# A two-layer graph convolution with routed experts: layer 2's product moved into layer 1's rounds

## What was changed

Layer 2's product for block d-1 is made inside round d of layer 1: ScalarE scales the summed block, TensorE turns it behind the round's first batch, ScalarE cuts it (relu) in the second, TensorE multiplies by W2 in the third, ScalarE makes the self-loop's share (stored to HBM by SyncE) and the high half, and VectorE makes the low half between the two `values` of the round. The scales of both layers come from bounds by the norms of the weights, so no maximum over the products is waited for in layer 2; layer 1's halves are made in portions between the first buckets. The second halves lie where the sums lay, so w1 and most of w3 load during layer 2, w2's first three chunks go where the sums lay, and SyncE and ScalarE pad the lists with four plain transfers each.

```diff
 PE, rounds():
                     aggregate(q, BATCHES * d + q, d, dr)
+                    if q == 0 and not first:
+                        turn_agg(d - 1, 1 - dr)
+                    if q == 2 and not first:
+                        agg_times(d - 1, 1 - dr)
                     if bucket and q < 5:
                         prefix(d + 2, (0, 1, 2, 4, 5)[q])
+            def turn_agg(b, r):
+                pe.wait_ge(agg_scaled, b + 1)
+                for k in range(KC):
+                    mm = nc.tensor.transpose(psT_now[r][:, k], z_now[:, k * P:(k + 1) * P], ident[:])
+                mm.then_inc(agg_turned, 1)
+            def agg_times(b, r):
+                pe.wait_ge(agg_cut, b + 1)
+                pe.wait_ge(parts2_made, b + 1)
+                for k in range(KC):
+                    mm = nc.tensor.matmul(psM_now[r], zT_now[:, k], gw[:, 1, k], start=k == 0, stop=k == KC - 1)
+                mm.then_inc(agg_times_w, 1)
 ACT, block_cells():
                     take_cells(d, q + 1, (dr + q + 1) % 2, first)
+                    if q == 0 and not first:
+                        scale_agg(d - 1)
+                    if q == 1 and not first:
+                        cut_agg(d - 1, 1 - dr)
+                    if q == 3 and not first:
+                        keep_product(d - 1, 1 - dr, stores)
                     if q == 3 and slots_of_next:
                         keep_slots(d + 1, 1 - dr, first)
+            def scale_agg(b):
+                gate(act, sums_taken, b + 3)
+                gate(act, agg_turned, b + 1)
+                nc.scalar.activation(z_now, acc_block(b), ACT.Copy, scale=dis_unscaled[:, bass.ds(b, 1)]).then_inc(agg_scaled, 1)
+            def keep_product(b, r, stores):
+                gate(act, agg_times_w, b + 2)
...
+                nc.scalar.activation(rest_now[r], psM_now[r], ACT.Copy, scale=rest_scale[:, bass.ds(b, 1)]).then_inc(rest_made, 1)
+                nc.scalar.activation(half2(0, b), psM_now[r], ACT.Copy, scale=scale2[:, bass.ds(b, 1)]).then_inc(high2_made, 1)
 DVE, block_hots():
                 cell_hots(d, dr, 1, 1)
                 if not first:
                     take_sums(d - 1, 1 - dr)
+                    scale_rest(d - 1)
                 if slots_of_next:
                     slot_hots(d + 1, 0)
...
                     cell_hots(d + 1, 1 - dr, 0, 0)
+                if not first:
+                    low2(d - 1, 1 - dr)
                 if bucket:
                     values(d + 2, 1)
+            def low2(b, r):
+                gate(dve, high2_made, b + 1)
+                v.scalar_tensor_tensor(half2(1, b), psM_now[r], scale2[:, bass.ds(b, 1)], half2(0, b), ALU.mult, ALU.subtract).then_inc(parts2_made, 1)
 SP, before the tiles, and the same on ACT with fill(act, 1):
-            for k in range(KC):
-                sp.dma_start(w13[:, 0, k], w1_src[:, k]).then_inc(w13_loaded, 16)
...
+            for c in range(W2_KEPT):
+                sp.dma_start(w2_rows(c), w2_src[:, c]).then_inc(w2_loaded, 16)
+            sp.wait_ge(fill_ready, 1)
+            fill(sp, 0)
 POOL:
-            for e in range(NE):
-                pool.indirect_dma_start(out=lists, out_offset=bass.IndirectOffsetOnAxis(ap=ering_i[:, 0, e:e + 1], axis=0),
-                                        in_=yb[:, e % 2], in_offset=None).then_inc(yb_written[e % 2], 16)
```

More of the change, by code:

```diff
@@ L443, in build @@
         gates_now = sem("gates_now")
-        out_stored = sem("out_stored")
+        out_stored = [sem(f"out_stored{r}") for r in range(ZR)]
         def held_at(b):
@@ L492, in _ @@
             sp.dma_start(rw[:], router.rearrange("(k p) e -> p k e", p=P)).then_inc(weights_loaded, 16)
[L494 to L497, removed]
+            for r in range(2):
+                sp.sem_inc(rest_stored[r], 16)
             left_regs = [sp.alloc_register(f"sp_left{q}") for q in range(2)]
@@ L515, in _ @@
                     sp.dma_start(kept_rows(BATCHES * d + q), cells[q].rearrange("p t n -> p (t n)")).then_inc(cells_stored[q], 16)
[L516 to L521 removed]
+                    if q == 5 and not first:
+                        store_rest(d - 1, 1 - dr)
@@ new lines, in _ @@
+            store_cells(0, 0, first=True)
+            with sp.Fori(0, (NB - 1) // 2, 1) as i:
+                store_cells(2 * i + 1, 1)
+                store_cells(2 * i + 2, 0)
+            store_rest(NB - 1, (NB - 1) % 2)
+            with if_left(sp, left_regs):
+                for r in range(2):
+                    sp.wait_ge(rest_stored[r], 16 * (rests(r) + 1))
+                sp.dma_start(gr_i[0:GP, :], dst_spans).then_inc(left_moved, 16)
+                sp.wait_ge(left_phase, 1)
+                sp.dma_start(bounds_dram.rearrange("(p q) c -> p (q c)", q=GQ), gbo[0:GP, :]).then_inc(left_moved, 16)
+                sp.wait_ge(left_moved, 32)
+                sp.dma_start(bounds, bounds_dram.rearrange("(a g) c -> a (g c)", a=1)).then_inc(left_moved, 16)
+                sp.wait_ge(parts_made, NBLK)
@@ L546, in _ @@
             for r in range(2):
+                sp.wait_ge(rest_stored[r], 16 * (rests(r) + 1))
+            for r in range(2):
+                fetch_rest(r, r, first=True)
                 fetch_x(r, r, first=True)
             fetch_block(1)
+            w1_src = w1.rearrange("(k p) n -> p k n", p=P)
             w3_src = w3.rearrange("(k p) n -> p k n", p=P)
@@ L613, in _ @@
             left_regs = [pool.alloc_register(f"pool_left{q}") for q in range(2)]
-            for layer in range(2):
-                pool.wait_ge(cells_used, BATCHES + NB * BATCHES)
-                with if_left(pool, left_regs):
+            with if_left(pool, left_regs):
+                for layer in range(2):
                     for r in range(2):
@@ new lines, in _, with in_turn @@
+            for r in range(2):
+                normal(1 - r, 1 + r)
+                turned(r, r)
+            junk = xg.rearrange("p r d -> p (r d)")
+            for n, of in enumerate((gw[:, 0].rearrange("p k n -> p (k n)"), gw[:, 1].rearrange("p k n -> p (k n)"), b1col[:])):
+                nc.scalar.activation(junk[:, 0:of.shape[1]], of, ACT.Square, accum_out=squares_of_w[:, n:n + 1]).then_inc(weights_squared, 1)
+                act.wait_ge(weights_squared, n + 1)
+            def in_turn(i, last=False):
+                for r in range(2):
+                    if not (last and r == 1):
+                        normal(1 - r, 2 * i + (r + 3))
+                    turned(r, 2 * i + (r + 2))
+                    product_of(r, 2 * i + r)
+                    squares(r, 2 * i + r)
@@ new lines, in _, with keep_prefix @@
+            with act.Fori(0, NBLK // 2 - 2, 1) as i:
+                in_turn(i)
+            in_turn(NBLK // 2 - 2, last=True)
+            for r in range(2):
+                product_of(r, NBLK - 2 + r)
+                squares(r, NBLK - 2 + r)
+            act.wait_ge(norms_summed, 1)
+            nc.scalar.activation(norms_of_w[:], psNorms, ACT.Sqrt).then_inc(norms_rooted, 1)
+            root(2, dis_hl[0:HI, 0:LO], count_row[0:HI, :])
+            def keep_prefix(b, c, first=False):
+                gate(act, prefix_made, CHUNKS * b + (c + 1))
+                if c == 0 and not first:
+                    gate(act, hits_made, b)
+                nc.scalar.activation(near[:, c, :, 0:NB].rearrange("p g s t -> p g t s"), psPrefix.rearrange("p (g t) s -> p g t s", t=2),
+                                     ACT.Relu).then_inc(prefix_kept, 1)
@@ new lines, in keep_slots, with highs @@
+            def keep_slots(b, par, first=False):
+                gate(act, slots_summed, 3 * b + 3)
+                if not first:
+                    gate(act, cell_hots_made, UNITS * b - UNITS)
+                nc.scalar.copy(slots[:, par], psSlot)
+                nc.scalar.copy(loops[:, bass.ds(b, 1)], psSlot[:, 0, NB:SC]).then_inc(slots_kept, 1)
+            def highs(first, count):
+                for b in range(first, first + count):
+                    nc.scalar.activation(parts[:, 0, b], acc[:, b], ACT.Copy, scale=row_scale[:, b:b + 1]).then_inc(high_made, 1)
@@ new lines, in _, with take_cells @@
+            act.wait_ge(scale_made, 1)
+            highs(0, 2)
+            for c in range(CHUNKS):
+                keep_prefix(0, c, first=True)
+                highs(2 + 2 * c, 2)
+            highs(14, 8)
+            keep_slots(0, 0, first=True)
+            for c in range(CHUNKS):
+                highs(22 + 4 * c, 4)
+                keep_prefix(1, c)
+            highs(46, NBLK - 46)
+            act.wait_ge(top_spread, 1)
+            root(3, limits[:, 3:4], psScale)
+            def take_cells(d, q, r, first):
+                n = BATCHES * d + q
+                gate(act, cells_counted, n + 3)
+                if not first:
+                    gate(act, cells_stored[q], d * 16)
+                    gate(act, cells_used, n + 1)
```

(308 more changed lines are left out.)

922 lines of the change are left out of this document (342 added, 580 removed).

## What the kernel has to compute

```python
def conv(z, W, b):
    h = z @ W
    msg = h[src] * norm[:, None]          # norm = dis[src] * dis[dst]
    return segment_sum(msg, dst, n) + b
z = relu(conv(layernorm(x), W1, b1))       # layer 1
z = conv(z, W2, b2)                        # layer 2
x = x + z / max(norm(z), 1e-12)
flat = layernorm(x)                        # router, top 2 of 8 experts
x = x + sum over the two experts of gate * (silu(flat @ w1) * (flat @ w3)) @ w2
```

## Baseline

| what | before |
|---|---|
| time, median of 3 runs | 2990.11 us (2989.14 to 2997.02) |
| profiled execution: its time, its span | 2996.9 us, 2994.8 us |
| busy share of the span: TensorE, VectorE, ScalarE | 89%, 56%, 32% |
| mean granted TensorE clock | 0.961 |
| halves made before the rounds | 245.2 to 274.7 us |
| one round of layer 1 (one VectorE instruction to the same one a round later) | 615.25 to 637.26 us, 22.0 us |
| 225 to 1300 us: TensorE, VectorE, ScalarE busy | 967.6, 841.3, 496.5 us of 1075 |
| first tile of the experts' loop on TensorE | 2114.3 us |

### Its profile

The page is one execution under the profiler, slowest core; times in us unless marked ns, Lnnn a source line. Parts: engine busy times, 40 slices in busy tenths (PEclk is TensorE's granted clock), DMA queues, the critical chain, the costliest instruction groups (busy, mean ns, idle before and its releaser), DMA issues.

```text
span 2994.8 us, 68822 instructions
## 1 busy us (share of the span) xinstructions
PE 2673.9 (89%) x21976; PEld 2163.4 (72%) x21977; DVE 1679.4 (56%) x3568; ACT 959.7 (32%) x1868; POOL 270.0 (9%) x218
## 2 busy tenths in 40 slices
PE   3873999999999999998599999994799999999998
PEld 2862777777777777776498888883577777777776
DVE  9986787787887877875523333334233333333333
ACT  1544444444444444446411111111122222222221
POOL 0000000000000000000001022214011121111112
PEclk9995999999999999999799999996899999999999
DMA  3000211111111111111166576666222122212221
GB/s 117 0 1 10 75 74 70 74 74 70 74 71 73 74 70 74 74 74 47 47 178 187 170 216 196 184 183 228 57 32 32 31 32 34 32 31 32 33 32 25
DMA packets 163866, 238.37 MB, mean 80 GB/s; under 512 B 19867, under 2 KB 159420, under 8 KB 163056
## 3 DMA queue, kind: packets, MB, share of 16 engines
q1 hardware_dynamic: 136026, 203.50, 21.3%
q0 software_dynamic: 20736, 27.32, 5.3%
q10 hardware_dynamic: 7020, 6.40, 0.6%
HBM read 124.74 MB, written 113.06 MB: 79 GB/s over the span
## 4 chain that ended last, share of the span: by engine, by line
PE 66%; DVE 12%; issue 10%; DVEq 2%; DMA 1%; ACT 1%; POOL 1%; ACTq 0%; SPq 0%; POOLq 0%
PE ps L989 24%; PE ps L1143 16%; PE ps L1160 9%; PE ps L960 3%; PE ps L972 3%; PE ps L1152 2%; DVE late L1491 2%; PE ps L950 2%; DVE late L1403 2%; DVE hid L1397 2%; DVE late L1414 2%; DVE late L1432 2%; PE ps L944 1%; PE ps L932 1%; PE ps L904 1%
## 5 line engine op out<-in xcount | busy, mean ns | idle before, releaser
L989 PE MATMUL ps<-w 128*128 128x256 f16 x9604 | 1136.8, 275 | 39.6 <-DVE tick L1655 32.0
L989 PEld LDWEIGHTS ps<-w 128*128 128x128 f16 x9604 | 930.9, 99 | 157.3 <-issue 38.4
L1143 PE MATMUL ps<-w,tiles 128*128 x1696 | 507.8, 452 | 2.9 <-DVE hid L1837 2.2
L1491 DVE TENSOR_TENSOR late<-late,w 128x1792 bf16<-128x1792 bf16 (+1 forms) x392 | 381.6, 986 | 129.9 <-PE ps L972 122.6
L1143 PEld LDWEIGHTS ps<-w,tiles 128*128 128x128 f32 x1696 | 322.1, 190 | 156.2 <-issue 5.6
L764 ACT CAST w<-ps 128x896 f16<-128x896 f32 x343 | 310.7, 906 | 153.5 <-PE ps L972 146.2
L732 ACT ACTIVATE tiles<-ps 128x392 bf16<-128x392 f32 x294 | 186.0, 633 | 456.8 <-PE ps L950 448.8
L1160 PE MATMUL ps<-late,hid 114*128 x1272 | 298.5, 384 | 3.5 <-DVE tiles L1865 3.5
L1837 DVE TENSOR_TENSOR hid<-hid,ps 128x684 f32<-128x684 f32 x106 | 91.9, 867 | 329.9 <-PE ps L1152 293.8
L634 POOL DMA_INDIRECT expert_lists<-late,pos_i x98 | 96.9, 989 | 1987.5 <-PE ps L989 1629.4
L1160 PEld LDWEIGHTS ps<-late,hid 114*128 114x128 f32 x1272 | 232.9, 190 | 35.5 <-issue 4.1
(11 more groups left out here) (231 smaller groups left out, 2624.2 us busy)
## 6 DMA issues: line engine op xcount, KB each, us to landing
cells<-w SPq DMA_DIRECT2D x343, 224.0 KB, 1.9
w<-cells SPq DMA_DIRECT2D x343, 224.0 KB, 3.2
tiles<-expert_lists SPq DMA_DIRECT2D x106, 130.0 KB, 2.1
w<-in_w SPq DMA_DIRECT2D x3, 2736.0 KB, 15.5
acc<-in_x SPq DMA_DIRECT2D x1, 6144.0 KB
late<-in_x SPq DMA_DIRECT2D x48, 128.0 KB, 2.1
out_rows<-acc ACTq DMA_DIRECT2D x48, 128.0 KB
late<-in_w SPq DMA_DIRECT2D x24, 114.0 KB
```

What stands on the lines that cost most here:

```text
L989: mm = nc.tensor.matmul(psSum[dr], cells[q][:, c], parts[:, part, q * CELLS + c], start=q == 0 and c == 0 and part == 0, stop=q == BATCHES ...
L1143: mm = nc.tensor.matmul(ps[:, 2 * a + c, 0:HH], xT[:, r, k], w13[:, a, k, bass.ds(e * HP + c * HH, HH)], start=k == 0, stop=k == KC - 1)
L1491: ins = v.tensor_tensor(cell_hot[u % 2][a][:, 0:cells_of // 2], at.unsqueeze(2).to_broadcast([P, cells_of // 2, P, 2]), pair_numbers.unsqu ...
```

## Forecast, written ahead of the run

It took alternating VectorE and TensorE halves, neither hiding the other, to bound the rounds: 2990 - 100 - 20 - 12 + 150 = 3008 us. It predicted 3006 us, range 2945 to 3045.

## On the chip

The edit cost 4.2% of the run time.

The changed kernel takes 3117.18 us (median of 4, 3114.81 to 3122.15) against 2993.28 us before in the same comparison: ratio 1.0417, 95% interval 1.0398 to 1.0436. It is slower by 124 us, far more than the 13 to 16 us that were forecast, and outside the range.

A forecast was written before the change was run, and what follows sets the result against it.

The forecast's parts named there:

- The two halves of a round alternate, so work added to either lengthens it: Layer 1's rounds: VectorE and TensorE work in turn, neither hiding the other; product 0.88 us, low half about 0.5 us added.
- its dear part: The turn in TensorE's order, ahead of bucket prefix and build: waiting for sums and ScalarE's scaling, 1.6 us more a round.
- The separate stage of layer 2's product goes, 100 us: Between layer 1's last batch and layer 2's start: 100 of 109 us go, 9 us left for the last block's chain.
- Some 12 us at the start: At the kernel's start: halves begun earlier save some 12 us.
- Some 20 us of the 42 before the first tile: Wait before the first tile: padding by other queues and earlier weights take away some 20 of 42 us.
- The turn waits, ends 1.0 us after the sums, prefix and build add 1.5 us, so the slot sums start 2.5 us after the taken sums; 1.6 us more a round: Each full round on TensorE: slot sums start 2.5 us after the taken sums instead of 0.93, 1.6 us more.
- The sum of the prediction, 3008 us: Whole kernel: 2990 less 100, 20 and 12, plus 150 us for the rounds, gives 3008 us.
- The rival that it named: Rounds: the turn's wait hides behind queued TensorE work; some 1.8 us a round, 85 us in all, about 2943 us; no separate chance.
- the gains, put at 132 us: Outside the rounds: 100 us from the separate product, 20 before the first tile, 12 at the start.
- the growth of the rounds, put at 150: About 47 full rounds of layer 1: added work and the turn cost 3.2 us a round, 150 us.

## Looking back

### Why the prediction was wrong in size

Main cause: the turn of the last block's sums was put where TensorE has to stand idle for it, some 3.3 us in every round, and TensorE then ran about a quarter of every round at the lower of its two clock levels (mean granted clock of the rounds 0.88, before the change 0.98). With that idle time filled by matmuls whose result nobody reads, the granted clock was 1.00 and the kernel took 3002.4 us instead of 3117.2: the lower clock cost 115 us, nearly the whole loss of 124. (The kernel before paid some 14 us to short spells of the lower clock too, an estimate from its eleven rounds of about 23.1 us among rounds of about 21.8; against its clock the price is about 100 us.) With the turn one batch later, behind work that TensorE had anyway, it took 2968.9 us, 0.9% faster than before the change.

Point by point:

- *The two halves of a round alternate, so work added to either lengthens it.* Right. With the turn in its better place the rounds were 85 us longer than before, 1.8 us each; the prediction had 0.9 us for the product, 0.5 for the low half, 0.2 for ScalarE's copies, and the turn itself, 0.44 us as it measured behind the filled wait, inside its dear part.
- *The separate stage of layer 2's product goes, 100 us.* Right: from the last batch to layer 2's first product it was 108.9 us and became 9.2.
- *Some 12 us at the start.* 16 us.
- *Some 20 us of the 42 before the first tile.* The wait there did shrink by 18 us, but the whole stretch of layer 2 by only 4.2. TensorE's waits for cells read back rose from 7.3 to 20.6 us, of which 5.2 lie at layer 2's first product and so count in the stretch before. That leaves 8 us more inside layer 2. Some 6 us there and 5 us in the experts' loop are not traced to a cause.
- *The turn waits, ends 1.0 us after the sums, prefix and build add 1.5 us, so the slot sums start 2.5 us after the taken sums; 1.6 us more a round.* This is the step that failed. The wait was seen, and without the clock its price was about right: in the filled kernel, where the wait stays and the clock does not fall, the slot sums started 2.54 us after the end of the taken sums, and rounds at full clock took 1.3 us more than with the turn one batch later (24.67 and 23.36 us), where 1.2 us were forecast (1.6 less the turn's 0.44). But every piece behind the wait was taken at the duration that it had in a TensorE at full clock. In the changed kernel the slot sums started 3.72 us after the end of the taken sums, not 2.5, and behind them the slot sums and the first batch were slow too. In one round of the chain the build, the slot sums and the batch took 4.45 us behind the idle time and 2.64 one batch later: 1.8 us. The prefix matmuls (1.06 us against 0.65 in the filled kernel) and the turn (0.69 against 0.44) add 0.7. About 2.5 us in some 46 rounds is 115 us, which is what filling the wait gave back.

The sum of the prediction, 3008 us, had every wait at full clock, and the kernel with the clock held up measured 3002. That they lie so close is in part luck: in that kernel the gains, put at 132 us, came to 120 with the experts' loop counted in, and the growth of the rounds, put at 150, came to 122, so two errors cancel. The rival that it named, that the wait would hide behind queued work and the rounds grow by 85 us, is what the later turn does: its rounds grew by 85 us (2969 us where 2943 were named, for the gains were smaller); the rival that was needed, that an idle stretch also makes the work after it slower, was not on the list. The profile before gave a hint: it shows the granted clock at 0.75 and 0.74 in stretches where TensorE was idle for tens of microseconds (32 and 42 us), and at 0.98 in rounds where its longest wait was 0.8 us:

```profile
1450.00:1500.00 50.00, 27.61 (x240) 24.17 (x241) 22.26 (x57) 13.45 (x37) 0.00 (x0) 0.75 0.28 76
2100.00:2140.00 40.00, 22.84 (x83) 15.53 (x84) 4.09 (x7) 6.28 (x9) 0.00 (x0) 0.74 0.17 62
```

A new wait of some 3 us lay between the two and was priced as if it were the second.

The Trainium skill, in "TensorE: Matmul & The Clock Gate", section "HAM oscillation — how this bites in real kernels", describes a like pattern for a kernel that waits for a DMA, some 3 to 5 us, between short bursts of matmuls and starts every burst cold. The traces here agree that the work behind a wait that returns in every round runs slow: the granted clock was 0.88 with the wait, 1.00 with the wait filled. Here waits of some 3.3 us in the changed kernel did it, and even of some 2.3 us, below those of the page, in the kernel before with the wait alone.

### What to carry to other kernels

When work is moved into a loop that keeps TensorE busy, look at what stands in front of each moved instruction in TensorE's order: one that needs a result of this very round stops everything behind it, and one batch later it may cost only its own length. Price a new idle stretch of TensorE at its length and again at the slowdown of the matmuls behind it, and read the granted clock of the stretch, not of the run. To tell the two prices apart, fill the wait with matmuls that nobody reads.

### What the runs showed of the hardware

- A wait put into the kernel before, with nothing else changed, left TensorE idle for some 2.3 us in every round, lowered the granted clock of the rounds from 0.98 to 0.93 and cost 82 us in all, the later start of the work behind it included (one run); some 3.3 us, with the product in the rounds, lowered it to 0.88. In rounds whose waits were at most 0.8 us it was 0.97 to 0.98.
- The lower clock costs nothing in the idle time itself but behind it: fourteen matmuls of 256 columns took 2.59 us in the chain instead of 1.53, 1.7 times as long, where the two levels, 1.2 and 2.4 GHz, stand at 1 to 2, and the same matmuls one batch later in the same round were at full speed again.
- Twenty-four useless matmuls, 2.78 us in every round, made the changed kernel 115 us faster and held the clock at 1.00, above the 0.98 of the kernel before.
